# Relative-position logits staged in the band's own memory, and a new order of their writes and reads

**Profile.** One profiled execution on the slowest core, in us unless ns is written; L12 is line 12 of the kernel. 1 busy time (PEld: TensorE's weight loads), 2 busy tenths in 40 slices (PEclk: granted clock), 3 DMA queues, 4 the chain that ended last, 5 costly groups with the idle time before them and its releaser, 6 DMA issues.

```text
span 170.4 us, 3380 instructions; the slowest of 8 cores (165.3 to 170.4 us)
## 1 busy us (share of the span) xinstructions
PE 158.2 (93%) x1109; PEld 134.3 (79%) x1109; DVE 89.3 (52%) x284; ACT 88.3 (52%) x219; POOL 80.5 (47%) x112
## 2 busy tenths in 40 slices
PE   7893999999799999999999789999999799999992
PEld 7792888788588889999996578555776698999980
DVE  2449643535996448536442326978862374333321
ACT  3454457759845335576534363556554554653430
POOL 3623287688658646535560201555240106548550
PEclk9999599999999999999999969999999999999999
DMA  4899991000000000009791899955000000000001
GB/s 92 200 268 344 327 324 77 0 4 4 0 2 0 0 0 4 0 0 374 163 363 53 248 308 297 319 170 243 0 6 0 0 4 0 2 0 4 0 0 31
DMA packets 5872, 18.02 MB, mean 106 GB/s; under 512 B 736, under 2 KB 2016, under 8 KB 5728
## 3 DMA queue, kind: packets, MB, share of 16 engines
q1 hardware_dynamic: 5856, 17.82, 32.9%
HBM read 12.31 MB, written 5.51 MB: 105 GB/s over the span
## 4 chain that ended last, share of the span: by engine, by line
PE 76%; DVE 7%; DMA 7%; ACT 3%; issue 2%; SPq 2%; POOL 1%; DVEq 0%; ACTq 0%; POOLq 0%
PE bank L1066 19%; PE bank L1029 10%; PE bank L1030 9%; PE bank L1033 9%; PE bank L1159 6%; DMA band<-w_in 5%; PE bank L1181 4%; PE bank L1048 4%; PE bank L984 3%; DMA rel_rows<-rl 2%; PE bank L1146 2%; DVE g L728 2%; PE bank L1091 1%; DVE w_lo L809 1%; PE bank L1125 1%
## 5 line engine op out<-in xcount | busy, mean ns | idle before, releaser
L591 POOL TENSOR_TENSOR g<-g,weight 128x256 f32<-128x256 f32 (+1 forms) x66 | 54.2, 839 | 37.5 <-DVE g L728 21.9
L1029 PE MATMUL bank<-xhi,w_hi 128*128 128x256 f32 (+1 forms) x144 | 54.9, 381 | 5.1 <-DVE w_lo L809 4.1
L728 DVE TENSOR_TENSOR g<-th,bank 128x256 f32<-128x256 f32 (+1 forms) x66 | 29.7, 454 | 43.5 <-ACT th L863 40.3
L863 ACT ACTIVATE th<-bank 128x256 f32<-128x256 f32 (+1 forms) x72 | 29.6, 411 | 41.2 <-PE bank L1033 40.6
L1066 PE MATMUL bank<-g,w 128*128 128x256 f32 (+1 forms) x144 | 47.1, 415 | 0.0
L1033 PE MATMUL bank<-xlo,w_hi 128*128 128x256 f32 (+1 forms) x144 | 43.0, 298 | 0.0
L1030 PE MATMUL bank<-xhi,w_lo 128*128 128x256 f32 (+1 forms) x144 | 42.9, 298 | 0.0
L1029 PEld LDWEIGHTS bank<-xhi,w_hi 128*128 128x128 f32 x144 | 27.1, 188 | 10.1 <-issue 6.3
L1030 PEld LDWEIGHTS bank<-xhi,w_lo 128*128 128x128 f32 x144 | 27.1, 188 | 3.3 <-issue 0.4
L1033 PEld LDWEIGHTS bank<-xlo,w_hi 128*128 128x128 f32 x144 | 27.1, 188 | 0.3 <-DVE xlo L660 0.3
L1066 PEld LDWEIGHTS bank<-g,w 128*128 128x128 f32 x144 | 22.7, 192 | 1.4 <-issue 0.6
(11 more groups left out here) (107 smaller groups left out, 201.1 us busy)
## 6 DMA issues: line engine op xcount, KB each, us to landing
rel_rows<-rl SPq DMA_DIRECT2D x8, 656.0 KB, 6.8
band<-rel_rows SPq DMA_DIRECT2D x8, 656.0 KB, 6.6
band<-w_in SPq DMA_DIRECT2D x4, 384.0 KB, 9.1
sc<-pick_in SPq DMA_DIRECT2D x1, 1024.0 KB, 14.4
w<-w_in SPq DMA_DIRECT2D x2, 384.0 KB, 10.1
band<-w_in SPq DMA_DIRECT2D x1, 512.0 KB, 10.0
w<-w_in SPq DMA_DIRECT2D x1, 512.0 KB, 12.2
band<-w_in SPq DMA_DIRECT2D x1, 448.0 KB, 11.3
```

The costliest lines, as they stand in the source:

```text
L591: nc.gpsimd.tensor_tensor(gc[0:m, at, 0:w], g[0:m, n % G_RING, 0:w], weight[0:m, UNITS[u][0][0], 0:w], ALU.mult).then_inc(s_gc, 1)
L728: nc.vector.tensor_tensor(to, th[0:m, n % TH_RING, 0:w], h3, ALU.mult).then_inc(s_g, 1)
L863: nc.scalar.activation(th[0:m, n % TH_RING, 0:w], bank[0:m, b1, c1:c1 + w], ACT.Silu).then_inc(s_th, 1)
L1029: mm(out, hi_w[:, cols], hi_x, start=True, stop=False)
```

**Starting point.**

| | before |
|---|---|
| median of 3 runs | 170.46 us (170.27 to 171.33) |
| profiled execution | 172.44 us; span of its slowest core, core 0: 170.4 us |
| core 0, mean granted TensorE clock | 0.980 of full |
| core 1 (shortest): span, clock | 165.3 us, 1.000 |
| spans of all 8 cores | 165.3 to 170.4 us |
| TensorE, VectorE, ScalarE, GpSimd busy | 93%, 52%, 52%, 47% |
| chain that ended last: TensorE, VectorE, DMA, ScalarE | 76%, 7%, 7%, 3% |
| chain: DMA rel_rows<-rl | 2% |
| writes rel_rows<-rl, 8 x 656 KB, issue to landing | 6.8 us median |
| reads band<-rel_rows, 8 x 656 KB, issue to landing | 6.6 us median |

**Task.**

```python
x = x + 0.5 * ffn(layernorm(x))                   # 8 experts, top 2, and a shared one
q, k, v = split(layernorm(x) @ qkv_w.T + qkv_b)   # 16 heads of 8
logits = einsum('bhqd,bhkd->bhqk', q, k) * scale
rel = einsum('lbhd,hmd->lbhm', q, rel_emb)        # 199 relative places for each query
pos = skew(rel)                                   # pos[l, m] = rel[l, m - l + 99], -1e8 outside the band
probs = softmax(logits + pos)
x = x + einsum('bhqk,bhkd->bhqd', probs, v) @ proj_w.T + proj_b
x = x + 0.5 * ffn(layernorm(x))
```

**Change tried.** The ring `rl` goes. Pieces are copied to the place in `band` where their group will later be read to, written to DRAM from there and read back over it. So no copy waits for a buffer. GpSimd's blank columns now go to all 32 heads of `band` rather than to the 12 of the ring, and wait for the last of the weights to be split. The DMA queue takes writes (0, n) and reads (1, n) in a listed order: all reads of the first tile stand ahead of the first write of the second. The transposes of job 1's result (`back`) come after two of the late pieces rather than after three.

```diff
@@ -86,7 +86,7 @@
 PAD = P
 ROW = H * WIN
 CHUNK = 4 * WIN
-ROWS_RING, READ_LAG = 3, 2
+QUEUE = [(0, 0), (0, 1), (0, 2), (1, 0), (0, 3), (1, 1), (1, 2), (1, 3), (0, 4), (0, 5), (1, 4), (0, 6), (1, 5), (0, 7), (1, 6), (1, 7)]
 
 KEYS = [(max(0, qt * P - HALO), min(NK, (qt + 1) * P + HALO) - max(0, qt * P - HALO)) for qt in range(QT)]
 BAND_AT = [ROW * qt for qt in range(QT + 1)]
@@ -237,8 +237,8 @@
         rounds[i].append(("warm", 1, DOT_BANK, 2 * NU - 3))
     steps += sum(rounds, [])
 
-    steps += [("drain", 1)] + [("piece", m) for m in range(PAIRS, PAIRS + 3)] + [("back", 1)]
-    steps += [("piece", m) for m in range(PAIRS + 3, 2 * PAIRS)]
+    steps += [("drain", 1)] + [("piece", m) for m in range(PAIRS, PAIRS + 2)] + [("back", 1)]
+    steps += [("piece", m) for m in range(PAIRS + 2, 2 * PAIRS)]
     for n, t in ((3, 0), (4, 1)):
         steps += [("add", 1, t), ("stat", n, t), ("variance", n), ("rsqrt", n)]
     steps += [("warm", 12, DOT_BANK), ("scale", 3), ("scale", 4), ("turned", 1), ("warm", 4, DOT_BANK), ("proj", "k"), ("proj", "q"), ("function", 1), ("warm", 9, DOT_BANK)]
@@ -331,7 +331,7 @@
         w3_hi = sb("w3_hi", [P, WUP], F32R); w3_lo = sb("w3_lo", [P, WUP], F32R)
         w2 = sb("w2", [P, NU, D])
 
-        band = sb("band", [P, max(2 * WUP, BAND_AT[-1])])
+        band = sb("band", [P, BAND_AT[-1]])
         skew = [band[:, BAND_AT[qt]:BAND_AT[qt + 1]].rearrange("p (h w) -> p h w", h=H) for qt in range(QT)]
 
         small = sb("small", [P, SMALL_AT[-1]])
@@ -366,8 +366,7 @@
         q = sb("q", [P, NJ, NQ], F32R); k = sb("k", [P, NJ, NK], F32R)
         v = sb("v", [P, 3, H, VW])
 
-        rl = sb("rl", [P, ROWS_RING * CHUNK])
-        rel, rel_rest, rel_high, rel_split = (rl[:, i * NJ * RW:(i + 1) * NJ * RW] for i in range(4))
+        rel, rel_rest, rel_high, rel_split = (band[:, 2 * WUP + i * NJ * RW:2 * WUP + (i + 1) * NJ * RW] for i in range(4))
         sc = [sb("sc0", [P, SC_RING[0], KEY_TILES[0] * P]),
               weight[:].rearrange("p e w -> p (e w)")[:, 0:SC_RING[1] * KEY_TILES[1] * P].rearrange("p (n k) -> p n k", n=SC_RING[1])]
         smax = sb("smax", [P, SMAX_RING]); orec = sb("orec", [P, H])
@@ -480,7 +479,7 @@
 
         def piece_move(m):
             n, row = m // 2, 2 * (m % 2)
-            heads = rl[:, n % ROWS_RING * CHUNK:(n % ROWS_RING + 1) * CHUNK].rearrange("p (h w) -> p h w", h=4)
+            heads = band[:, n * CHUNK:(n + 1) * CHUNK].rearrange("p (h w) -> p h w", h=4)
             return (heads[:, row:row + 2, PAD:PAD + NREL],
                     bank[:, piece_bank(m), 0:2 * RW].rearrange("p (r w) -> p r w", r=2)[:, :, 0:NREL])
 
@@ -529,25 +528,19 @@
                 for m in (2 * n, 2 * n + 1):
                     sp.wait_ge(*copied(m))
                 sp.dma_start(rows_d[qt].rearrange("(p w) -> p w", p=P)[:, j * CHUNK:(j + 1) * CHUNK],
-                             rl[:, n % ROWS_RING * CHUNK:(n % ROWS_RING + 1) * CHUNK]).then_inc(s_rows[n], 16)
+                             band[:, n * CHUNK:(n + 1) * CHUNK]).then_inc(s_rows[n], 16)
 
             def read_rows(n):
                 qt, j = divmod(n, NJ)
                 for m in (n, qt * NJ + (j + 1) % NJ):
                     sp.wait_ge(s_rows[m], 16)
-                if n == 0:
-                    for done in low_done(len(PARTS) - 1):
-                        sp.wait_ge(*done)
                 src = bass.AP(rows_d.tensor, rows_d.offset + qt * P * ROW + j * CHUNK + PAD - (HALO - REACH), [[ROW - 1, P], [1, CHUNK]])
                 c0 = BAND_AT[qt] + j * CHUNK
                 sp.dma_start(band[:, c0:c0 + CHUNK], src).then_inc(s_band[n], 16)
 
             sp.wait_ge(s_pad, 2)
-            for n in range(GROUPS + READ_LAG):
-                if n < GROUPS:
-                    write_rows(n)
-                if n >= READ_LAG:
-                    read_rows(n - READ_LAG)
+            for back, n in QUEUE:
+                (write_rows, read_rows)[back](n)
             for t in OWN:
                 sp.wait_ge(s_add, len(ADDS) - len(OWN) + t + 1)
                 sp.dma_start(out_d[t * P:(t + 1) * P, :], x[:, t, :]).then_inc(s_out, 16)
@@ -593,8 +586,10 @@
 
             def pad():
 
-                heads = rl[:].rearrange("p (h w) -> p h w", w=WIN)
+                heads = band.rearrange("p (h w) -> p h w", w=WIN)
                 pool.wait_ge(s_relr, 7)
+                for done in low_done(len(PARTS) - 1):
+                    pool.wait_ge(*done)
                 nc.gpsimd.memset(heads[:, :, 0:PAD], NEG).then_inc(s_pad, 1)
                 nc.gpsimd.memset(heads[:, :, PAD + NREL:WIN], NEG).then_inc(s_pad, 1)
 
@@ -753,8 +748,6 @@
             def piece(m):
                 if m % 2 and m < PAIRS:
                     dve.wait_ge(s_pad, 2)
-                    if m // 2 >= ROWS_RING:
-                        dve.wait_ge(s_rows[m // 2 - ROWS_RING], 16)
                     dve.wait_ge(s_r, m + 1)
                     nc.vector.tensor_scalar(*piece_move(m), 1.0, None, ALU.mult).then_inc(s_rl[1], 1)
 
@@ -933,8 +926,6 @@
             def piece(m):
                 if m % 2 == 0 or m >= PAIRS:
                     act.wait_ge(s_pad, 2)
-                    if m // 2 >= ROWS_RING:
-                        act.wait_ge(s_rows[m // 2 - ROWS_RING], 16)
                     act.wait_ge(s_r, m + 1)
                     nc.scalar.copy(*piece_move(m)).then_inc(s_rl[0], 1)
```

**Effect.** Run time went up by 2.3%.

| | before | changed |
|---|---|---|
| median | 170.65 us (170.27 to 171.33) | 174.29 us (174.01 to 176.44) |
| ratio, 95% interval | | 1.023 (1.017 to 1.029) |
| spans of the 8 cores, profiled execution | 165.3 to 170.4 us | 168.6 to 172.1 us |
| VectorE waits for band<-rel_rows, per core | 1.5 us on one core, none on seven | 3.8 to 7.3 us on all eight |
| ScalarE waits for a ring buffer, per core | 2.1 to 3.6 us on all eight | none |

The change made the kernel 2.3% slower. Ratios and intervals leave disturbed runs out, so they need not be the quotient of the medians.

What follows compares the result with a forecast made beforehand. It took ScalarE's copies of relative-logit pieces, then turned tokens, ahead of TensorE's projections to decide at the second feed-forward job's end. Sum: 170.5 minus 1.9 minus, most likely, 1.4, stated as 167.1 us; range 165.7 to 169.2.

Steps and rivals of the forecast that it cites:

- The copies no longer wait for a ring buffer: End of the second feed-forward job: without the ring, the turned tokens' copy moves from 98.31 to about 96.5, 1.8 us less.
- The back-transpose one piece earlier: End of the second feed-forward job: doing the back-transpose one piece earlier may add a gain of 0.1 to 0.2 us.
- Without that gap TensorE keeps its clock: Key and query projections: if the shorter gap keeps the clock, 1.0 to 1.5 us more gained; six chances in ten.
- The wider blanking: GpSimd blanks 4096 columns in place of 1536, about 2.3 us more, absorbed by a later idle time of 3.70 us.
- The last two reads: Second tile's DMA queue: last reads, issued at 112.64 before, should go out at about the same time or slightly earlier.
- The strongest way to slower: Second tile: alternating writes and reads land last rows late, attention stalls 5 us or more, about 172.5 us; slower 0.05.

**Why the prediction was right in its first half and wrong in its sum.**

The main cause of the slowdown is the order in which the one DMA queue takes the second tile's writes and reads, not the new place of the data. Each read has to wait until its group's write and that of the next group have landed (the last read: that of the tile's first group), and in the new order the writes of groups 6 and 7, whose data had long been ready, stood behind such reads. With the second tile's four writes put ahead of its reads and everything else of the change kept, the kernel took 167.94 us against 171.12 before (ratio 0.985, interval 0.978 to 0.992); the change as made had 1.023 (1.017 to 1.029). These two kernels differ in nothing but that order; each ratio is against the kernel before on the same chip.

Core 2 in the three kernels, times from the span's start. Core 0, the slowest core of the kernel before, reached the end of job 1 3 us later than the same core after the change. It was 2.9 us later already where GpSimd splits the last of the feed-forward weights (39.52 against 36.61), ahead of everything that the change touches, so the accounting is done on a core without that:

| us | before | changed | changed, writes first |
|---|---|---|---|
| yT copied, end of job 1 | 89.20 | 88.68 | 89.59 |
| turned tokens copied | 96.52 | 93.32 | 94.23 |
| last q copied from PSUM | 102.83 | 98.09 | 98.98 |
| first score of group 4 | 112.08 | 107.35 | 108.23 |
| first score of group 5 | 114.41 | 112.08 | 111.08 |
| first score of group 6 | 117.53 | 118.81 | 113.69 |
| second tile's x after attention | 131.16 | 134.61 | 127.41 |
| end of the span | 168.7 | 172.1 | 164.8 |

Point by point:

- **The copies no longer wait for a ring buffer, and the projections start 1.8 us earlier: right.** On core 0 the way from the copy of yT to that of the turned tokens went from 6.46 to 4.64 us, 1.8 less; on core 2, whose ring wait had been longer (3.6 us against 2.7 for the last two copies), from 7.32 to 4.64.
- **The back-transpose one piece earlier brings 0.1 to 0.2 us: it brought nothing.** From the copy of yT to the turning of the tokens it took 4.24 us before (core 0) and 4.23 after (core 2).
- **Without that gap TensorE keeps its clock at the projections, worth 1.0 to 1.5 us: right, at the upper edge.** On core 2 the way from the copy of the turned tokens to the last q copy went from 6.31 to 4.77 us, 1.5 less, on core 0 from 6.33 to 4.76, 1.6 less; core 2's granted clock in the stretch from 98 to 108 us went from 0.87 to 1.00. On core 1, which had kept its clock before, that way stayed as it was (4.79 and 4.76), and the way from yT to the last q copy shrank by 1.2 us only (10.64 to 9.40); on core 0 by 3.4 us in all (12.79 to 9.40), against 3.3 in the sum of the prediction. The Trainium skill, TensorE: Matmul & The Clock Gate, Part 1, calls the low clock the default, which activity lifts; the trace agrees in that both places of low clock here lie right behind a gap of TensorE. A gap did not bring it on every core: cores 1, 6 and 7 of the kernel before kept 1.00 though ScalarE waited 2.1 to 2.8 us for its ring buffer there.
- **The wider blanking costs GpSimd some 2.3 us that its idle time absorbs: right.** 2.1 us more, and the idle time behind it 2.2 us less.
- **The last two reads are issued at about the same time as before or a little earlier: wrong, and this is the step that failed.** On core 0 they went from 112.64 to 115.16 us, although job 1 ended 2.9 us earlier there; measured from the copy of yT they are 5.4 us later (20.8 to 26.2). I had seen that reads queue behind waits for writes. I had not priced what that does to the writes behind those reads, and put it at nothing in the sum: it makes a series of landings. Three of 7.6, 7.4 and 7.0 us and a read of 4.9 stand in the chain of core 2. Before, one write more was out ahead, and on core 2 the last two reads were issued from 108.14 on. Between the first scores of groups 4 and 6 this cost 6.0 us on core 2 (5.45 to 11.46) and 6.5 on core 0 (5.45 to 11.94).
- **The strongest way to slower, that the alternating transfers land the last rows so late that attention stalls by 5 us or more: this is what happened**, and I gave slower one chance in twenty. The waits were 6.7 us on core 2 and 7.2 on core 0. On six of the eight cores the stall had a second price that the rival left out: the clock fell behind it or during it. From group 6 to the second tile's x core 2 took 15.8 us in the changed kernel, 13.6 in the one before, 13.7 in the one with writes first. Core 0 kept its clock through the stall, and there the same way took 13.3 us after and 13.6 before. What decides on which core the clock falls is not shown.

The sum on core 2: 0.5 us earlier at the end of job 1, 4.2 gained by the last q copy, 6.0 lost from group 4 to group 6 (5.45 to 11.46 us), 2.2 lost from there to the second tile's x, nothing behind it. That is 3.4 to 3.5 us more, and the spans differ by 3.4. The prediction's own sum, 170.5 less 1.9 and 1.4, gives 167.2 and not the 167.1 that it states; nothing hangs on it. The 167.94 us with the writes first lies in its range, so its gains were sized about right (3.2 us below 171.12, against 3.3 in the sum), and what failed is the price of the order.

One rival blamed the new place, that data in the band is slower to write or read back. It falls: with the band and the old order the kernel took 169.35 us (ratio 0.990, interval 0.985 to 0.994), and with the ring kept and only the new order put in it took 174.12 us (1.018, 1.013 to 1.022). In that last kernel the loss showed elsewhere: the first tile's reads were still moving when write 4 went out, it landed after 7.7 us on the slowest core rather than 5.0 on a core of the kernel before that was equally far, and ScalarE waited 3.0 to 6.3 us for its ring buffer, against 2.1 to 3.6. That the order is at fault is shown in both kernels; that it must show as late reads is not so.

What stays open: whether three writes ahead are as good as four. Their ratios are 0.986 (0.979 to 0.993) and 0.985 (0.978 to 0.992), but with three ahead VectorE still waited for reads by up to 4.0 us on a core, with four by up to 1.3 (one profile each).

**What to carry to other kernels.**

In a queue that takes its entries in order, an entry that waits holds back everything behind it, ready or not. List the entries with the landing that each waits for, and count how many landings must follow one another; price each at the full time from issue to landing with the real traffic beside it (7 us here for 656 KB), not at its bytes. Producers' writes belong ahead of reads that wait for them, unless a read is needed sooner than that. When a change lets a consumer start earlier, compare its new need with the new issue time of its data, on one core, from a common event.

**What the runs showed of the hardware that was not expected.**

In the changed kernel each round of a read and a write begins with DMA engines that move none of its data. On core 2, reads and writes were issued at 106.47 and 106.88; in the half-microsecond windows below (the last two columns are the DMA engines' share and GB/s) nothing moves until after 108.00. At least 1.5 us pass from the read's issue before a byte moves; cut finer, data moved first 1.8 us after this read's issue, and 2.4 and 1.6 us after those at 98.61 and 113.89. On core 0 the same three took 1.0 to 1.4 us. A write with a read beside it took 7 us to land.

```profile
106.50:107.00 0.50, 0.50 (x12) 0.26 (x12) 0.38 (x3) 0.46 (x2) 0.27 (x1) 1.00 0.00 0
107.00:107.50 0.50, 0.50 (x7) 0.39 (x4) 0.15 (x1) 0.00 (x0) 0.21 (x1) 1.00 0.00 0
107.50:108.00 0.50, 0.50 (x11) 0.19 (x9) 0.50 (x3) 0.35 (x2) 0.00 (x0) 1.00 0.00 0
108.00:108.50 0.50, 0.50 (x10) 0.34 (x4) 0.50 (x4) 0.31 (x2) 0.12 (x1) 1.00 0.73 52
```

A write that finds the engines idle starts sooner. In the kernel before, write 4 of core 2 was issued at 90.69 with nothing in flight, and its data moved from 0.8 us after that:

```profile
91.20:91.40 0.20, 0.20 (x1) 0.05 (x1) 0.20 (x2) 0.20 (x2) 0.06 (x1) 1.00 0.00 0
91.40:91.60 0.20, 0.20 (x2) 0.15 (x1) 0.17 (x2) 0.20 (x2) 0.20 (x1) 1.00 0.77 315
```

The Trainium skill, DMA: Bandwidth & Descriptors, Specifications, gives about 0.6 us to the first byte for transfers issued as these are. The lone write with its 0.8 us is near that; the reads, issued right behind the landing of a write, are not, and for them the measurement decides. Why they start later is not shown.
